# A fused attention and expert kernel: the query's spectrum projected early and copied, the context's multiplied from PSUM, and the aggregate made by halves

## The chip, the cores and the metric

The kernel runs on one core of a Trainium2 chip. The metric is the device time of one execution in microseconds. A core has five engines with a queue each, and an engine works through its own queue strictly in the order written: TensorE (PE, matrix products into PSUM; its weight loads are PEld), VectorE (DVE), ScalarE (ACT), GpSimd (POOL, which cannot read PSUM here and works on SBUF only), and SyncE (SP, which here issues all DMAs). They meet through semaphores: an instruction waits until a counter has reached a value, and whatever stands behind it in its queue waits with it.

## The reference

For each of 32 batches, x and a context are 128 rows by 1024 columns. Four layers follow each other, each on the layer-normalised x and each added to x:

```python
# 1. autocorrelation attention, by FFT over the 128 rows, column by column
qf, kf = fft(layernorm(x)), fft(ctx)
corr = ifft(qf * conj(kf)).real
w, idx = top_k(corr, 9); w = softmax(w)
out = sum_i w[i] * ctx[min(idx[i] + pos, 127)]
# 2. base matrix 1024x1024 with bias, plus 8 low-rank experts of rank 16, top 2
# 3. attention over channels: 8 heads, window of 16 keys and values from ctx
# 4. 4 low-rank experts of rank 16, top 2, without a base matrix
```

The Fourier transforms are products with tables of cosines and sines. A real signal of 128 values has a spectrum of 65 cosines and 63 sines, so one product with a 128 x 128 table gives it, rows 0 to 63 the real and rows 64 to 127 the imaginary parts. The product of the query's spectrum with the conjugate of the context's needs real by real, imaginary by imaginary and the two crossed terms.

## The kernel before

**Stages.** A batch passes three stages, and step i of the main loop runs them for three batches at once. Stage A (functions `a_...`) is layer 1 in PSUM banks `pa` (four banks; `pa_lo` is the first two, `pa_hi` the last two). Stage B (`b_...`) is layer 2 and the keys, values and queries of layer 3, in `pb` (two banks). Stage C (`c_...`) is the attention of layer 3 and layer 4, in `pc` (two banks). Each engine has a function `step(i, live)` that writes out the order of its queue by hand; `live(n)` says that the stage with lag n has a batch. There are 32 batches and no unrolling beyond that: the same order repeats every step, once fill and drain are left out.

**Stage A around the change.** `a_context` (line 495 to 497, three fp16 products per half, since the context is kept as a high and a low half) puts the context's spectrum into `pa_lo`. `a_query` (line 486) puts the spectrum of the normalised x into `pa_hi`, in fp32. ScalarE copies the context's spectrum out: `a_values` makes `v_im` (the spectrum with its two 64-row halves exchanged, two copies) and `v_re` (as it is, one copy). VectorE's `a_product` multiplies the query's spectrum, read from PSUM, by both (lines 1059 and 1061: `c2` lies in `rest`, `c1` in `xn_a`). `a_corr` (lines 523 and 524) turns the two products into the correlation, in `pa_lo`; VectorE finds the nine largest (`a_top`, `a_ninth`). `a_context_long` projects the context with two other tables into `pa_hi`, n = 0 and 1; ScalarE's `a_values_long` copies them into `v_re` and `v_im`. Later the weights are transposed (line 545) and projected (`a_weights`, line 486), VectorE makes four products (`a_products`, line 1104), GpSimd adds them in pairs (`a_sum`, line 1419: n = 0 into `rest`, n = 1 into `prob`), and `a_aggregate` (line 561) multiplies the sums by two tables and accumulates in `pa_lo`. `a_residual` (line 1112) adds x; it signals `x1_out`.

**What stands near it.** Stage B: `b_norm` (line 1020), `variance` (1024), GpSimd's `root` (1392 to 1397) and `b_norm_rows` (line 1037) make `xn_b`, which TensorE transposes (`rows_to_features`, line 575, pb); ScalarE and VectorE split it into halves (776, 1130); `b_router` is line 591 and the base projection line 602, ending with lines 608 to 610; VectorE's line 1138 takes its result. `b_queries` is TensorE's line 486 into pb, ScalarE's 863 and VectorE's 1146 (`sc`). `b_query_blocks` (ScalarE's line 876, GpSimd's 1445) spread the queries into `q_diag`; `c_scores` on TensorE (649, 655 to 657) waits for the first half of them with g = 0. Stage C: `xn_c` lies in `p_hl`, is transposed by line 575 (pc), copied by ScalarE's `c_features` (776, `sc_t`), multiplied by `c_router` (689); `gates` makes `mid_hl`; `c_mid` (695) transposes it, ScalarE's `experts_mid` copies it (`mid_t`), `c_delta` is lines 702 and 703, and VectorE's `c_result` (line 1258) takes it by halves. VectorE's `c_scores` is line 1216 and `c_subtract` line 1226. SP's `place_values` (line 439) copies the transposed values into `v_diag` with DMAs.

## Time and profile before

| what | value |
|---|---|
| median of 3 runs | 1845.26 us (1844.0 to 1845.53) |
| profiled execution, own time | 1846.75 us |
| its span, first to last instruction | 1845.0 us |
| TensorE busy | 1704.8 us, 92% |
| VectorE busy | 1567.8 us, 85% |
| ScalarE busy | 1130.9 us, 61% |
| GpSimd busy | 892.9 us, 48% |

Times of rows are microseconds from the start of the span. In the timeline each row has the start, the length from the first start to the last end, the engine, the line, the operation with its output and inputs, how many instructions it merges, and in brackets how long the engine was idle in front of it and what ended that. Instructions of one engine overlap by a little, TensorE's by more: the distance from start to start is what one costs in a row of them, the length is what a waiting engine sees. Tiles appear under the name of the memory that they share: `even_words` holds `xt_h` and `xt_l`, `sc` the queries, `sc_t` the transposed `xn_c`, `xn_a` also `wt` and `c1`.

### The profile page before, as it was taken

The page shows a single profiled execution, that of the slowest core. Times are in us where ns is not written, and L with a number is a line of the kernel's source. Part 1 is how long each engine was busy: PE and PEld are TensorE (multiplying, and loading weights), DVE is VectorE, ACT ScalarE, POOL GpSimd, SP SyncE. Part 2 cuts the span into 40 slices and gives each one's busy share as a digit, 9 for nine tenths or more (in the row PEclk, how much of TensorE's full clock was granted, in tenths as well). Part 3 has the DMA queues.
Part 4 walks back from the last instruction along what each step waited for, and adds up shares of the span by engine and source line. Part 5 has one row for each costly group of instructions (what it writes and reads, how often), then busy time and mean ns, then how long its engine had stood idle before and what let it go on. Part 6 is the DMA issues. An engine that isn't in the chain of part 4 may idle for free.

```text
span 1845.0 us, 48106 instructions
## 1 busy us (share of the span) xinstructions
PE 1704.8 (92%) x19296; PEld 1082.1 (59%) x19296; DVE 1567.8 (85%) x4726; ACT 1130.9 (61%) x1929; POOL 892.9 (48%) x869
## 2 busy tenths in 40 slices
PE   4689999999999999999999999999999999999975
PEld 2356566666556666556666655666665566666553
DVE  6778898889889888988888988988898898888853
ACT  5257656666656665665666666666566566667542
POOL 2345544455554545554455555454555545455432
PEclk7899999999999999999999999999999999999995
DMA  6033322343332233332233343223433322333220
GB/s 217 28 58 70 58 49 48 56 70 70 69 46 48 50 68 70 70 59 51 49 53 69 70 70 52 50 51 59 70 70 59 55 48 50 70 70 59 24 36 24
DMA packets 549359, 111.37 MB, mean 60 GB/s; under 512 B 531088, under 2 KB 531344, under 8 KB 548624
## 3 DMA queue, kind: packets, MB, share of 16 engines
q1 hardware_dynamic: 549136, 108.30, 31.5%
q8 instruction: 152, 2.49, 0.6%
q14 instruction: 71, 0.58, 0.1%
HBM read 57.94 MB, written 16.78 MB: 40 GB/s over the span
## 4 chain that ended last, share of the span: by engine, by line
PE 57%; DVE 20%; ACT 10%; POOL 7%; issue 6%; DMA 0%; DVEq 0%; SPq 0%; POOLq 0%; ACTq 0%
PE pb L602 18%; PE pc L677 8%; ACT q_diag L876 6%; PE pa L561 4%; POOL prob L1419 4%; PE pa L523 3%; ACT v_im L776 3%; PE pa L495 3%; PE pa L524 3%; PE pa L496 3%; PE pa L497 3%; PE pb L591 3%; DVE rows_c L1248 2%; DVE x_c L1138 2%; POOL rest L1419 2%
## 5 line engine op out<-in xcount | busy, mean ns | idle before, releaser
L602 PE MATMUL pb<-w_base_h,even_words 128*128 128x512 f16 x1024 | 324.8, 379 | 0.0
L1426 POOL TENSOR_TENSOR p_hl<-sc,p_hl 128x512 f16<-128x512 f32 x128 | 164.3, 1284 | 220.5 <-ACT p_hl L776 220.5
L1453 POOL TENSOR_TENSOR sc<-sc,sc_rec 128x512 f32<-128x512 f32 x128 | 134.1, 1048 | 262.0 <-DVE sc_rec L1235 262.0
L876 ACT ACTIVATE q_diag<-sc,own 128x512 f32<-128x512 f32 x384 | 244.3, 710 | 3.1 <-DVE sc L1146 3.1
L602 PE MATMUL pb<-w_base_l,even_words 128*128 128x512 f16 x512 | 193.9, 379 | 0.0
L486 PE MATMUL pa<-xn_a,tab 128*128 128x512 f32 x384 | 181.3, 609 | 3.8 <-ACT xn_a L776 3.8
L677 PEld LDWEIGHTS pc<-sc_t,v_diag 128*128 128x128 f16 x6144 | 170.2, 97 | 20.6 <-DVE sc_t L1242 5.9
L677 PE MATMUL pc<-sc_t,v_diag 128*128 128x32 f16 x6144 | 173.9, 177 | 5.5 <-DVE sc_t L1242 5.5
L655 PE MATMUL pc<-k_h,q_diag 128*128 128x32 f16 x2048 | 168.8, 177 | 0.0
L656 PE MATMUL pc<-k_l,q_diag 128*128 128x32 f16 x2048 | 168.3, 177 | 0.0
L657 PE MATMUL pc<-k_h,q_diag 128*128 128x32 f16 x2048 | 168.3, 177 | 0.0
L656 PEld LDWEIGHTS pc<-k_l,q_diag 128*128 128x128 f16 x2048 | 158.5, 97 | 15.6 <-issue 0.8
L602 PEld LDWEIGHTS pb<-w_base_h,even_words 128*128 128x128 f16 x1024 | 99.8, 97 | 113.7
L655 PEld LDWEIGHTS pc<-k_h,q_diag 128*128 128x128 f16 x2048 | 160.9, 97 | 7.9
L776 ACT ACTIVATE v_im<-pa 64x1024 f32<-64x1024 f32 (+1 forms) x96 | 97.9, 1020 | 100.3 <-PE pa L497 98.8
L657 PEld LDWEIGHTS pc<-k_h,q_diag 128*128 128x128 f16 x2048 | 158.2, 97 | 0.0
L776 ACT ACTIVATE rows_c<-pc 64x256 f32<-64x256 f32 x256 | 96.0, 375 | 95.5 <-PE pc L677 92.4
L1216 DVE TENSOR_REDUCE sc_max<-pc 128x16 f32<-128x512 f32 x128 | 84.5, 660 | 76.9 <-PE pc L657 76.9
L776 ACT ACTIVATE p_hl<-sc 128x512 f16<-128x512 f32 x128 | 100.9, 788 | 55.5 <-POOL sc L1453 51.9
L495 PE MATMUL pa<-ctx_hl,w_ctx_h 128*128 128x512 f16 x320 | 121.5, 380 | 13.8 <-POOL ctx_hl L1413 11.0
L1445 POOL TENSOR_TENSOR q_diag<-sc,own 128x512 f32<-128x512 f32 x128 | 129.2, 1044 | 5.5 <-DVE sc L1146 5.5
L1431 POOL TENSOR_TENSOR prob<-prob,rec_w 128x1024 f32<-128x1024 f32 x32 | 62.6, 1957 | 122.4 <-DVE rec_w L1094 122.4
(165 smaller groups left out, 4649.5 us busy)
## 6 DMA issues: line engine op xcount, KB each, us to landing
x_a<-in_x SPq DMA_DIRECT2D x32, 512.0 KB, 5.5
x_res<-in_ctx_in SPq DMA_DIRECT2D x32, 512.0 KB, 5.5
x_res<-in_x SPq DMA_DIRECT2D x32, 512.0 KB, 3.7
v_diag<-even_words SPq DMA_DIRECT2D x128, 128.0 KB, 4.9
v_diag<-p_hl SPq DMA_DIRECT2D x128, 128.0 KB, 4.9
out<-rows_c SPq DMA_DIRECT2D x32, 512.0 KB, 2.6
v_diag<-in_base_w SPq DMA_DIRECT2D x4, 1024.0 KB, 9.9
q_diag<-in_ra SPq DMA_DIRECT2D x1, 544.0 KB, 13.8
```

Source lines behind the costliest of these rows:

```text
L486: last = mm(place[:, n + h, :], lhsT, moving[:, h * HALF:(h + 1) * HALF], start=True, stop=True)
L495: mm(pa[:, n + h, :], w_ctx_h[:, table, :], high[:, cols], start=True, stop=False)
L602: mm(pb[:, h, :], rows[:, cols], weights[:, j, h * HALF:(h + 1) * HALF], start=(j == 0 and m == 0), stop=False)
L655: mm(place, q_halves[:, blk, :, HI], k_h[:, keys], start=False, stop=False)
L656: mm(place, q_halves[:, blk, :, HI], k_l[:, keys], start=False, stop=False)
L657: last = mm(place, q_halves[:, blk, :, LO], k_h[:, keys], start=False, stop=(i == GB - 1))
L677: last = mm(place, v_halves[:, blk % 2 * NBLK // 2 + blk // 2, :, v_part], p_halves[:, g % 2, i, :, p_part], start=(m == 0), stop=(m == 2))
L776: return nc.scalar.activation(dst, src, ACT.Copy)
L876: nc.scalar.activation(q_diag[:, blocks, head * QB:(head + 1) * QB], q_hl.rearrange("p (n t) -> p n t", t=QB)[:, blocks], ACT.Copy, scale= ...
L1426: g_.tensor_tensor(part[:, :, :, LO], sc[:, g % 2, :, :], part[:, :, :, HI], ALU.subtract)\
L1445: g_.tensor_tensor(q_diag[:, blocks, head * QB:(head + 1) * QB], q_hl.rearrange("p (n t) -> p n t", t=QB)[:, blocks], own[:, head:head + 1 ...
L1453: g_.tensor_tensor(sc[:, g % 2, :, :], sc[:, g % 2, :, :], sc_rec[:, blocks].unsqueeze(2).to_broadcast([P, GB, KEYS]), ALU.mult)\
```

## The change

TensorE: `a_query` moves from behind `c_scores(0)` to in front of the aggregate of the batch before; `a_context_long(0)` moves from between the two halves of the correlation to right behind `a_context`; `c_router` waits for each half of its input where it needs it. The aggregate is made by column halves: both products of one half, then both of the other. ScalarE: the copies are made of the query's spectrum in `pa_hi`, not of the context's, and stand further up in the queue, the two crossed ones in front of `experts_mid(1)` and the straight one behind it; `b_queries` moves in front of `c_features`, and the first two query blocks in front of `experts_exp(1)`. VectorE: the products read the context's spectrum from `pa_lo`; `a_product` moves in front of `b_norm_rows`, which moves in front of `c_scores(0)`; `b_queries` moves in front of `b_values(1)`; the residual is added by halves. GpSimd: the two sums are made by halves, four instructions instead of two. One table changes its sign, since the roles of the two spectra are exchanged.

```diff
-    corr_2 = np.concatenate([sin, -sin])
+    corr_2 = np.concatenate([-sin, sin])
...
-        sum_w = signal("sum_w", 2)
-        mm_agg = signal("mm_agg")
-        x1_out = signal("x1_out")
+        sum_w = signal("sum_w", 4)
+        mm_agg = signal("mm_agg", 2)
+        x1_out = signal("x1_out", 2)
...
             def a_context_long(b, n):
                 if n == 0:
-                    pe.wait_ge(prod_q.sem, prod_q.after(b))
-                    pe.wait_ge(prod_q2.sem, prod_q2.after(b))
+                    pe.wait_ge(v_out.sem, v_out.after(b))
...
-            def a_aggregate(b, n):
-                pe.wait_ge(sum_w.sem, sum_w.after(b, n + 1))
-                for h in range(2):
-                    last = mm(pa[:, h, :], tab[:, [AGG_RE, AGG_IM][n], :],
-                              [agg_re, agg_im][n][:, h * HALF:(h + 1) * HALF], start=(n == 0), stop=(n == 1))
-                if n == 1:
-                    last.then_inc(mm_agg.sem, 1)
+            def a_aggregate(b, h):
+                cols = slice(h * HALF, (h + 1) * HALF)
+                pe.wait_ge(sum_w.sem, sum_w.after(b, 2 * h + 1))
+                mm(pa[:, h, :], tab[:, AGG_RE, :], agg_re[:, cols], start=True, stop=False)
+                pe.wait_ge(sum_w.sem, sum_w.after(b, 2 * h + 2))
+                mm(pa[:, h, :], tab[:, AGG_IM, :], agg_im[:, cols], start=False, stop=True)\
+                    .then_inc(mm_agg.sem, 1)
...
             def c_router(b):
-                pe.wait_ge(xt_out[1].sem, xt_out[1].after(b))
                 for j in range(KT):
+                    if j % 4 == 0:
+                        pe.wait_ge(xt_out[1].sem, xt_out[1].after(b, j // 4 + 1))
...
                     c_router(i - 3)
+                if live(0):
+                    a_query(i)
                 if live(1):
                     a_aggregate(i - 1, 0)
                     a_aggregate(i - 1, 1)
...
                     a_context(i)
+                    a_context_long(i, 0)
                 if live(2):
                     c_scores(i - 2, 0)
-                if live(0):
-                    a_query(i)
                 if live(1):
                     rows_to_features(i - 1, 0, 1, xn_b, pb)
                 if live(2):
                     c_scores(i - 2, 1)
                 if live(0):
                     a_corr(i, 0)
-                    a_context_long(i, 0)
                     a_corr(i, 1)
...
-            def a_values(b):
-                act.wait_ge(mm_ctx.sem, mm_ctx.after(b))
+            def a_query_crossed(b):
+                act.wait_ge(mm_q.sem, mm_q.after(b))
                 if not first(b):
-                    act.wait_ge(sum_w.sem, sum_w.after(b - 1, 1))
+                    act.wait_ge(sum_w.sem, sum_w.after(b - 1, 3))
                 for half in range(2):
...
-                    copy(v_im[rows, :], pa_lo[other, :]).then_inc(v_out.sem, 1)
+                    copy(v_im[rows, :], pa[other, 2:4, :].rearrange("p n t -> p (n t)")).then_inc(v_out.sem, 1)
+
+            def a_query_same(b):
+                act.wait_ge(mm_q.sem, mm_q.after(b))
                 if not first(b):
                     act.wait_ge(sum_w.sem, sum_w.after(b - 1))
-                copy(v_re[:, :], pa_lo).then_inc(v_out.sem, 1)
+                copy(v_re[:, :], pa_hi).then_inc(v_out.sem, 1)
...
                     a_norm_rows(i)
+                if live(2):
+                    b_queries(i - 2)
                 if live(3):
                     c_features(i - 3, 0)
                     c_features(i - 3, 1)
                 if live(2):
-                    b_queries(i - 2)
-                if live(3):
-                    experts_exp(i - 3, 1, pc, E1)
-                if live(2):
                     b_query_blocks(i - 2, 0, 0)
                     b_query_blocks(i - 2, 5, 0)
+                if live(3):
+                    experts_exp(i - 3, 1, pc, E1)
+                if live(0):
+                    a_query_crossed(i)
+                if live(3):
+                    experts_mid(i - 3, 1)
+                if live(0):
+                    a_query_same(i)
+                if live(2):
                     b_query_blocks(i - 2, 1, 0)
-                if live(3):
-                    experts_mid(i - 3, 1)
-                if live(2):
                     b_query_blocks(i - 2, 3, 0)
...
-                if live(0):
-                    a_values(i)
...
             def a_product(b):
...
-                dve.wait_ge(mm_q.sem, mm_q.after(b))
+                dve.wait_ge(mm_ctx.sem, mm_ctx.after(b))
...
-                v.tensor_tensor(c2, pa_hi, v_im[:, :], ALU.mult).then_inc(prod_q2.sem, 1)
+                v.tensor_tensor(c2, pa_lo, v_im[:, :], ALU.mult).then_inc(prod_q2.sem, 1)
...
-                v.tensor_tensor(c1[:, :], pa_hi, v_re[:, :], ALU.mult).then_inc(prod_q.sem, 1)
+                v.tensor_tensor(c1[:, :], pa_lo, v_re[:, :], ALU.mult).then_inc(prod_q.sem, 1)
...
             def a_residual(b):
-                dve.wait_ge(mm_agg.sem, mm_agg.after(b))
...
-                v.tensor_tensor(x_b[:, :], pa_lo, x_res[:, :], ALU.add).then_inc(x1_out.sem, 1)
+                for h in range(2):
+                    cols = slice(h * HALF, (h + 1) * HALF)
+                    dve.wait_ge(mm_agg.sem, mm_agg.after(b, h + 1))
+                    v.tensor_tensor(x_b[:, cols], pa[:, h, :], x_res[:, cols], ALU.add).then_inc(x1_out.sem, 1)
...
+                    b_queries(i - 1)
                     b_values(i - 1, 1)
-                    b_queries(i - 1)
...
-                if live(1):
-                    c_scores(i - 1, 0)
-                if live(0):
-                    b_norm_rows(i, 1)
-                if live(1):
-                    c_subtract(i - 1, 0)
                 if live(-1):
                     a_product(i + 1)
+                if live(0):
+                    b_norm_rows(i, 1)
+                if live(1):
+                    c_scores(i - 1, 0)
+                if live(1):
+                    c_subtract(i - 1, 0)
...
-            def a_sum(b, n):
-                pool.wait_ge(prod_w.sem, prod_w.after(b, n + 3))
-                g_.tensor_tensor([agg_re, agg_im][n], [agg_re, agg_im][n], [v_im, v_re][n][:, :],
-                                 [ALU.add, ALU.subtract][n]).then_inc(sum_w.sem, 1)
+            def a_sum(b, h):
+                cols = slice(h * HALF, (h + 1) * HALF)
+                pool.wait_ge(prod_w.sem, prod_w.after(b, 3))
+                g_.tensor_tensor(agg_re[:, cols], agg_re[:, cols], v_im[:, cols], ALU.add).then_inc(sum_w.sem, 1)
+                pool.wait_ge(prod_w.sem, prod_w.after(b))
+                g_.tensor_tensor(agg_im[:, cols], agg_im[:, cols], v_re[:, cols], ALU.subtract)\
+                    .then_inc(sum_w.sem, 1)
```

## Rows read from the trace of the kernel before

**Rows 1.** The page: busy time, share of the span and instructions of each engine.

```profile
PE 1704.8 (92%) x19296; PEld 1082.1 (59%) x19296; DVE 1567.8 (85%) x4726; ACT 1130.9 (61%) x1929; POOL 892.9 (48%) x869
```

**Rows 2.** Windows: length, busy us (instructions) of PE, PEld, DVE, ACT, POOL, granted clock, DMA.

```profile
98.81:154.37 55.56, 49.72 (x572) 30.80 (x571) 42.98 (x127) 32.19 (x54) 25.85 (x25) 0.94 0.32 49
154.37:1730.16 1575.79, 1521.56 (x17489) 969.30 (x17488) 1391.86 (x4261) 1011.57 (x1739) 800.00 (x783) 1.00 0.33 59
```

**Rows 3.** Timeline of TensorE, 975 to 1002: start, length, line, operands, idle before.

```profile
975.45 1.88 PE L486 MATMUL pb<-xn_b,w_att 128*128 128x512 f32 x4
977.52 1.09 PE L575 MATMUL pc<-ident,p_hl 128*128 128x128 f32 x8 [0.19 <-DVE p_hl L1037]
979.36 2.00 PE L689 MATMUL pc<-w_ra,sc_t 128*128 128x68 f32 x16 [0.74 <-ACT sc_t L776]
981.19 1.93 PE L561 MATMUL pa<-rest,tab 128*128 128x512 f32 x4
983.41 1.98 PE L561 MATMUL pa<-prob,tab 128*128 128x512 f32 x4 [0.29 <-POOL prob L1419]
...
985.82 0.39 PE L702 MATMUL pc<-w_b_hh,mid_t 128*128 128x512 f16 x1 [0.37 <-ACT mid_t L776]
...
986.81 0.38 PE L495 MATMUL pa<-ctx_hl,w_ctx_h 128*128 128x512 f16 x1
...
988.10 0.38 PE L649 MATMUL pc<-band_bf,ident_bf 128*128 128x512 bf16 x1
...
989.53 1.96 PE L486 MATMUL pa<-xn_a,tab 128*128 128x512 f32 x4
991.33 1.04 PE L575 MATMUL pb<-ident,xn_b 128*128 128x128 f32 x8
...
994.04 0.49 PE L523 MATMUL pa<-tab,xn_a 128*128 128x128 f32 x2 [0.26 <-DVE xn_a L1061]
...
1001.73 0.22 PE L591 MATMUL pb<-w_ra_h,even_words 128*128 128x136 f16 x1
```

**Rows 4.** Timeline of ScalarE, 975 to 992.

```profile
978.22 1.08 ACT L776 ACTIVATE sc_t<-pc 128x512 f32<-128x512 f32 x2 [1.24 <-PE pc L575]
979.19 1.44 ACT L863 ACTIVATE sc<-pb,bias_att 128x1024 f16<-128x1024 f32 x1
...
985.66 3.78 ACT L876 ACTIVATE q_diag<-sc,own 128x512 f32<-128x512 f32 x6
989.46 2.06 ACT L776 ACTIVATE v_im<-pa 64x1024 f32<-64x1024 f32 x2
```

**Rows 5.** Timeline of GpSimd, 975 to 992.

```profile
978.68 2.36 POOL L1419 TENSOR_TENSOR rest<-rest,v_im 128x1024 f32<-128x1024 f32 x1 [2.81 <-DVE v_im L1104]
```

**Rows 6.** The page: group with count, busy us, mean ns, idle us before.

```profile
L1426 POOL TENSOR_TENSOR p_hl<-sc,p_hl 128x512 f16<-128x512 f32 x128 | 164.3, 1284 | 220.5 <-ACT p_hl L776 220.5
```

**Rows 7.** Timeline of VectorE, 985 to 994.

```profile
985.43 1.23 DVE L1112 TENSOR_TENSOR x_b<-pa,x_res 128x1024 f32<-128x1024 f32 x1 [1.21 <-PE pa L561]
986.89 0.69 DVE L1258 SCALAR_TENSOR_TENSOR rows_c<-pc,rows_c 128x512 f32<-128x512 f32 x1 [0.23 <-PE pc L703]
...
988.82 0.20 DVE L1024 BATCH_NORM_AGGREGATE small<-small 128x2 f32<-128x12 f32 x1
...
989.72 0.69 DVE L1216 TENSOR_REDUCE sc_max<-pc 128x16 f32<-128x512 f32 x1 [0.69 <-PE pc L657]
990.32 0.80 DVE L1037 TENSOR_SCALAR xn_b<-x_b,small 128x1024 f32<-128x1024 f32 x1
...
991.64 1.22 DVE L1059 TENSOR_TENSOR rest<-pa,v_im 128x1024 f32<-128x1024 f32 x1
992.77 1.22 DVE L1061 TENSOR_TENSOR xn_a<-pa,v_re 128x1024 f32<-128x1024 f32 x1
```

**Rows 8.** The page: DMA issues, KB each, us from issue to landing.

```profile
v_diag<-p_hl SPq DMA_DIRECT2D x128, 128.0 KB, 4.9
```

**Rows 9.** Timeline of VectorE, the first batch, 60 to 75.

```profile
66.02 7.38 DVE L1037 TENSOR_SCALAR xn_b<-x_b,small 128x1024 f32<-128x1024 f32 x1 [0.93 <-POOL small L1397]
```

More of the change, by code:

```diff
@@ L984, in step @@
                 if live(2):
-                    b_queries(i - 2)
+                    b_query_blocks(i - 2, 0, 0)
+                    b_query_blocks(i - 2, 5, 0)
                 if live(3):
                     experts_exp(i - 3, 1, pc, E1)
-                if live(2):
-                    b_query_blocks(i - 2, 0, 0)
-                    b_query_blocks(i - 2, 5, 0)
-                    b_query_blocks(i - 2, 1, 0)
+                if live(0):
+                    a_query_crossed(i)
                 if live(3):
                     experts_mid(i - 3, 1)
+                if live(0):
+                    a_query_same(i)
                 if live(2):
+                    b_query_blocks(i - 2, 1, 0)
                     b_query_blocks(i - 2, 3, 0)
@@ L1339, in step @@
                     variance(i, 1)
-                if live(1):
-                    c_scores(i - 1, 0)
+                if live(-1):
+                    a_product(i + 1)
                 if live(0):
@@ L1344, in step @@
                 if live(1):
+                    c_scores(i - 1, 0)
+                if live(1):
                     c_subtract(i - 1, 0)
-                if live(-1):
-                    a_product(i + 1)
                 if live(2):
```

## Prediction

> **What bounds the kernel now.** I read the page first, then the windows, then the timelines of one period engine by engine. TensorE is busy 92% of the span and VectorE 85% [rows 1]. A busy TensorE is not proof, because matmuls overlap, so the question is where it waits. The windows say that from the second to the last batch with all stages (VectorE's line 1138 of batch 1 to that of batch 30) 29 equal periods fill 1575.79 us, 54.3 us each, at a granted clock of 1.00 [rows 2]. So one period has to be read, and its result counted 29 times; fill and drain come on top.
>
> In TensorE's timeline the stretch from `b_router` (1001.73) to the end of the base projection has no wait. All waits lie in the other part [rows 3]: before the transposes of `xn_c` (0.2), before `c_router` (about 0.9: eight transposes from 977.52 are issued in 0.87, c_router starts at 979.36), between the two halves of the aggregate (four passes at 0.43 from 981.19 are issued by 982.91, the next starts at 983.41: 0.5), around `c_mid` (985.13 to 985.82: 0.7, mostly the copy's turn), 0.1 before the context, which waits for the residual, and 0.4 before the correlation at 994.04. The pass of 0.43 comes from four passes in 1.88 whose last lasts 0.59. What precedes the correlation is ScalarE's copies of the context's spectrum (989.46, after six blocks of queries in 3.78) and VectorE's two products (991.64, 992.77) [rows 4, 7].
>
> **The change, part by part.** All times below are for the period of the rows; everything resynchronises on TensorE at the end of the base projection, so the period's start is the same in both kernels.
>
> ScalarE now takes `b_queries` ahead of `c_features`. The projection ends at 975.45+1.88=977.33, so ScalarE starts at 977.37 and lasts 1.44; with the usual 0.1 of overlap the first copy of `xt_c` runs 978.7 to 979.3 where it ran from 978.22 [rows 3, 4]. `c_router` no longer waits for both copies but for the first, so it starts at 979.3: as before (979.36). The two edits cancel. Its 1.83 [rows 3] end at 981.14.
>
> `a_query` moves up to here: 4 passes, 1.75, to 982.89. Its operands are there: ScalarE wrote `xn_a` ahead of the copies of 978.22, and the last product of weights ends some 1.2 after the one that released GpSimd at 978.68 [rows 4, 5]. Where it stood, it took 1.80 (989.53 to 991.33) [rows 3].
>
> Sums: GpSimd starts them at 978.68, 2.36 for a whole one [rows 5]. By halves four take between 4.7 (exactly half each) and 5.1 (each like the dearest operation on 512 columns, 1.28 [rows 6]), so all are ready by 983.4 to 983.8. The first and second are needed at 982.9 and 983.8, the last at 985.5. Neither bound matters: the aggregate is no longer held by a sum, but it is held by the query in front of it. 8 passes from 982.89 end at 986.33, 1.2 later than now (985.13).
>
> `c_mid`, its copy and `c_delta` follow in order: +0.69 gives 987.02 for `c_delta`, which was 985.82. ScalarE is free for `mid_t`: its two crossed copies (1.05 apart, 2.06) start when the query ends, 983.1, and are done at 985.2 [rows 4]. Then it stands idle in front of `mid_t` for 1.5 us, and `a_query_same` (1.0) and the remaining first-half query blocks (4 at 0.61) end at 990.3. TensorE asks for these blocks in `c_scores(0)` at 990.47: hidden, with 0.1 to spare. If late, up to 1 us more would still be hidden behind VectorE (below).
>
> Residual: first half behind the first half of the aggregate, second half at 986.6 to 987.3; it was 985.43 to 986.66 [rows 7]. The context's wait for it vanishes behind `c_delta`, which ends issuing at 987.88. The context (1.29) runs to 989.17, `a_context_long(0)` (1.30, the same six matmuls) to 990.47, `c_scores(0)` (1.43) to 991.90 [rows 3]. Moving the long context takes 1.30 out of the piece behind 994.04.
>
> VectorE is where I see the loss. `c_result(0)` stands behind the residual and waits for `c_delta`: it now starts at 988.09 instead of 986.89. From there to the variance is 1.93, so 990.02 instead of 988.82 [rows 7]. The next in the queue was a reduction and then `b_norm_rows`; now it is `a_product`. It can start at once (context ready at 989.4, copies at 987.9): 990.15, and two products 1.13 apart let `b_norm_rows` start at 992.41 and end at 993.21. TensorE needs that `xn_b` at 991.90. It waits 1.36. Its transposes (0.87) take it to 994.13; meanwhile VectorE reduces the scores from 993.13 (0.60) and subtracts until 994.41 (0.69), and `c_scores(1)` waits for that, to 994.46: another 0.33. With 1.43 it ends at 995.89.
>
> The correlation therefore starts at 995.89 instead of 994.04, +1.85. Behind it stood 7.69 until `b_router` (994.04 to 1001.73), now 6.39 without the long context: 1002.28 instead of 1001.73. **+0.55 us per period, +16.0 us over 29.**
>
> Costed at nothing: VectorE's low half of the queries and its transpose swap places, both still end before `gates`, which starts at the same time. The copies of `v_diag` that SP issues after this transpose come 1.15 later; they land 4.9 after issue [rows 8] and are first asked for by `c_high(0)`, over 12 us later; what is queued behind them on SP is the context's load, wanted in the next period. GpSimd's bias addition waits for `xn_b` and starts 1.9 later, still before the first normalisation of scores. The changed sign in `corr_2` costs nothing. If the covers were gone, the transposes' placing would cost up to its 1.15.
>
> The batches without all stages gain. Step 0: GpSimd's clearing of `v_diag` holds `b_norm_rows` for 7.38 us [rows 9]; the products now run in front of it (-0.6), and the long context is gone from behind it (-1.3). The first interval, 55.56 long [rows 2], has no `c_delta` and no `c_result`: the long context gone (-1.3), and the query inside TensorE's wait for the sums (-1.4, to -3.7 if that also keeps the granted clock, whose mean here is 0.94). The last interval: behind the last sum stand two passes, not four (-0.86). The drain: ScalarE's copy of the queries no longer behind two copies of 1.08 together (taken -0.7, at most -1.1). The start, where all of the query's copies come behind query and context: between nothing and their 3.1, taken +0.4. Sum taken: -6.5, bounds -9 and -3.
>
> Profiled execution: 1846.75 us with a span of 1845.0, 1.5 above the median of 1845.26. +16.0-6.5=+9.5, which on the median gives **1854.8 us**.
>
> **A rule against the trace.** Row: the second product starts 1.13 after the first, which lasts 1.22, and other neighbours overlap alike [rows 7]. The Trainium skill, "VectorE: DVE Perf Modes", section "The DRAIN you can't avoid", says that the next VectorE operation doesn't start until the pipe is empty. By that rule the two products and the normalisation behind them would start 0.09 further apart each, 0.27 a period, and the sum would be 1863 instead of 1855; the trace doesn't agree.
>
> **The rivals.**
> (1) VectorE's queue doesn't bind, and TensorE runs through from `c_scores(0)` into transposes, scores and correlation. It would take a chain to `xn_b` 1.3 us shorter than I count. Then `b_router` starts at about 1000.6, -1.1 a period, -32-6.5: 1807 us. For it: the query now fills 1.0 of idle time that TensorE has between 981 and 986. Against: `c_delta`, 1.2 late, and two products of 2.26 in front of `xn_b` are all durations of rows. It turns to faster than before once the chain is 0.4 shorter than counted (0.15 a period, with the 6.5).
> (2) The two cancel: the chain is 0.2 to 0.45 shorter, say because `c_result` or the reduction overlaps more. 1842 to 1849 us. The change then does nothing that can be measured.
> (3) ScalarE's 1.5 us in front of `mid_t` bind: the first-half query blocks come later than TensorE's `c_scores(0)` by more than the 1.0 that VectorE hides. Each 0.3 beyond costs 9 us: about 1864. It needs ScalarE 1.1 us later than its rows say.
> (4) VectorE's operations do not overlap in the new order: with the two products and the normalisation 0.09 further apart each, +0.27 a period: 1863 us. The row of the products speaks against it.
>
> **Chances and range.** My forecast 0.70, of which 0.06 ends within 0.2%; (1) 0.11; (2) 0.09; (3) and (4) 0.05 each. About 0.2% (3.7 us) is what a measurement of this kernel can tell from no change. So faster 0.11, same 0.06+0.09=0.15, slower 0.64+0.10=0.74. The range: +0.3 to +0.8 a period (every wait on this chain off by a tenth or two) with -9 and -3 gives 1845 to 1866; it takes in (3) and (4) in part and leaves (1) out: 1843 to 1868.
>
> **What would show it.** In the profile after: the wait between the halves of the aggregate gone; `c_delta` about 1.2 us later against line 1138; line 702's wait for `mid_t` unchanged, while ScalarE idles about 1.5 in front of it; a new wait of some 1.4 us of TensorE in front of the transposes of `xn_b` (line 575, pb), released by VectorE's line 1037, in 29 periods; another of 0.3 in front of `c_scores(1)`; no wait in front of the correlation; period 54.9. Wrong would be: `b_norm_rows` done before `c_scores(0)` ends, or a wait in the stretch after `b_router` that was not there.

## The result, and the profile after

| | before | after |
|---|---|---|
| median of 4 runs | 1845.39 us (1844.0 to 1845.8) | 1857.89 us (1856.67 to 1858.04) |
| profiled execution, span | 1845.0 us | 1856.2 us |

The changed kernel is slower: ratio 1.0068, 95% interval 1.005 to 1.0085. Forecast were 1854.8 us, a range of 1843 to 1868, and slower with a chance of 0.74. The step comes out at +12.5 us where +9.5 was worked out.

The page of the kernel after, busy times and the row of the granted clock over 40 slices:

```profile
PE 1697.4 (91%) x19296; PEld 1083.1 (58%) x19296; DVE 1575.8 (85%) x4758; ACT 1128.3 (61%) x1929; POOL 901.0 (49%) x933
...
PEclk8899999999999999999999999999999999999985
```

Against [rows 1] VectorE and GpSimd are busy 8 us more each (the residual and the sums are now made by halves, with more instructions), TensorE 7 us less, and the span grew by 11.2. For TensorE, what was added is waiting.

The windows of the kernel after, cut at VectorE's line 1144 (line 1138 before) of the same batches as [rows 2]. Columns: window, length, busy us of PE, PEld, DVE, ACT, POOL with counts, granted clock, DMA share, GB/s:

```profile
97.98:149.37 51.39, 46.95 (x572) 29.59 (x571) 43.45 (x127) 32.18 (x54) 26.07 (x27) 1.00 0.32 53
149.37:1742.05 1592.68, 1515.64 (x17489) 971.27 (x17488) 1400.71 (x4291) 1008.79 (x1739) 807.32 (x841) 1.00 0.32 59
1742.05:1792.53 50.48, 45.26 (x550) 28.98 (x549) 35.96 (x79) 26.15 (x45) 22.84 (x23) 0.90 0.23 33
1792.53:1856.20 63.67, 35.18 (x458) 23.53 (x456) 27.92 (x70) 23.87 (x43) 15.55 (x18) 0.57 0.20 34
```

The 29 equal periods took 1575.79 us and take 1592.68: +16.89, 0.58 each. The rest of the kernel gained 5.7: the start ends 0.83 earlier (98.81 to 97.98), the first interval is 4.17 shorter (55.56 to 51.39, its granted clock 1.00 instead of 0.94), the last one 0.10 longer (50.38 before), the drain 0.79 shorter (64.46 before). 16.89 − 5.69 = 11.2, the growth of the span.

TensorE's waits in the kernel after. Columns: waiting engine, tile and line, what released it, us in total, times, longest:

```profile
PE pb L574 <- DVE xn_b L1041: 43.1, 32, 7.0
PE pc L689 <- ACT sc_t L776: 20.3, 31, 0.7
...
PE pc L648 <- DVE sc L1232: 12.4, 34, 1.6
```

The first of them is new in the regular periods. One period of the kernel after, that of the same batches as in [rows 3]; its VectorE line 1144 starts at 973.72, where the period of the rows of before has 969.6 for line 1138, so 4.1 is to be taken off for a comparison. TensorE:

```profile
981.62 1.09 PE L574 MATMUL pc<-ident,p_hl 128*128 128x128 f32 x8 [0.20 <-DVE p_hl L1041]
983.37 2.00 PE L689 MATMUL pc<-w_ra,sc_t 128*128 128x68 f32 x16 [0.66 <-ACT sc_t L776]
985.21 1.93 PE L486 MATMUL pa<-xn_a,tab 128*128 128x512 f32 x4
986.98 1.02 PE L560 MATMUL pa<-rest,tab 128*128 128x512 f32 x2
...
990.41 0.22 PE L695 MATMUL pc<-ident_h,mid_hl 128*128 128x128 f16 x1
991.00 0.39 PE L702 MATMUL pc<-w_b_hh,mid_t 128*128 128x512 f16 x1 [0.37 <-ACT mid_t L776]
...
994.46 0.38 PE L648 MATMUL pc<-band_bf,ident_bf 128*128 128x512 bf16 x1
...
997.24 1.09 PE L574 MATMUL pb<-ident,xn_b 128*128 128x128 f32 x8 [1.19 <-DVE xn_b L1041]
998.56 0.39 PE L648 MATMUL pc<-band_bf,ident_bf 128*128 128x512 bf16 x1 [0.23 <-DVE sc L1232]
...
1000.00 0.47 PE L523 MATMUL pa<-tab,xn_a 128*128 128x128 f32 x2
```

VectorE in the same period, from the residual on:

```profile
988.99 0.69 DVE L1118 TENSOR_TENSOR x_b<-pa,x_res 128x512 f32<-128x512 f32 x1 [0.66 <-PE pa L562]
990.61 0.69 DVE L1118 TENSOR_TENSOR x_b<-pa,x_res 128x512 f32<-128x512 f32 x1 [0.93 <-PE pa L562]
992.07 0.69 DVE L1264 SCALAR_TENSOR_TENSOR rows_c<-pc,rows_c 128x512 f32<-128x512 f32 x1 [0.77 <-PE pc L703]
...
994.12 1.21 DVE L1063 TENSOR_TENSOR rest<-pa,v_im 128x1024 f32<-128x1024 f32 x1
995.25 1.22 DVE L1065 TENSOR_TENSOR xn_a<-pa,v_re 128x1024 f32<-128x1024 f32 x1
996.38 0.81 DVE L1041 TENSOR_SCALAR xn_b<-x_b,small 128x1024 f32<-128x1024 f32 x1
997.10 0.68 DVE L1222 TENSOR_REDUCE sc_max<-pc 128x16 f32<-128x512 f32 x1
997.82 0.69 DVE L1232 TENSOR_TENSOR sc<-pc,sc_max 128x512 f32<-128x512 f32 x1
```

Read upwards from the wait of 1.19. TensorE has nothing to do from the end of `c_scores(0)` until `xn_b` exists. `xn_b` (996.38) stands behind two products (994.12), these behind `c_result(0)` and the variance (992.07), and `c_result(0)` behind `c_delta`, which stands behind the query and the aggregate. VectorE has not one gap from 992.07 on: its queue is the bound. The wait in front of the correlation [rows 3] is gone, but the correlation starts 26.28 after the period's line 1144, and started 24.4 after it.

ScalarE has the slack that was forecast, its wait for `c_mid` in front of `mid_t`:

```profile
990.67 0.28 ACT L776 ACTIVATE mid_t<-pc 128x128 f16<-128x128 f16 x1 [1.43 <-PE pc L695]
```

GpSimd, first and last of the four half sums:

```profile
982.77 1.27 POOL L1425 TENSOR_TENSOR rest<-rest,v_im 128x512 f32<-128x512 f32 x1 [2.81 <-DVE v_im L1108]
...
986.48 1.27 POOL L1427 TENSOR_TENSOR prob<-prob,v_re 128x512 f32<-128x512 f32 x1
```

### The profile page after: what moved, and what is told of

Read it like the earlier page. It is cut to its first block, busy times and chain, and to the rows that moved or that the text cites. A ratio compares the mean times of both kernels' runs of the same rounds, so it can differ in the third digit from the quotient of the medians.

```text
span 1856.2 us, 48201 instructions
## 1 busy us (share of the span) xinstructions
PE 1697.4 (91%) x19296; PEld 1083.1 (58%) x19296; DVE 1575.8 (85%) x4758; ACT 1128.3 (61%) x1929; POOL 901.0 (49%) x933
## 4 chain that ended last, share of the span: by engine, by line
PE 80%; DVE 14%; ACT 4%; issue 1%; POOL 1%; DMA 0%; SPq 0%; DVEq 0%; POOLq 0%; ACTq 0%
PE pb L601 18%; PE pa L486 9%; PE pc L676 8%; PE pc L689 3%; PE pa L523 3%; PE pa L524 3%; PE pa L560 3%; PE pc L486 3%; PE pa L562 3%; PE pb L486 3%; PE pb L590 2%; ACT sc L866 2%; PE pa L495 2%; PE pa L496 2%; PE pa L497 2%; DVE xn_a L1065 2%
## 5 line engine op out<-in xcount | busy, mean ns | idle before, releaser
L655 PEld LDWEIGHTS pc<-k_l,q_diag 128*128 128x128 f16 x2048 | 159.1, 97 | 16.2 <-issue 1.9
L486 PEld LDWEIGHTS pa<-xn_a,tab 128*128 128x128 f32 x384 | 72.1, 195 | 107.1 <-issue 91.7
L1425 POOL TENSOR_TENSOR rest<-rest,v_im 128x512 f32<-128x512 f32 x64 | 81.7, 1276 | 90.9 <-DVE v_im L1108 90.9
```

What stands on the lines that cost most here:

```text
L486: last = mm(place[:, n + h, :], lhsT, moving[:, h * HALF:(h + 1) * HALF], start=True, stop=True)
L655: mm(place, q_halves[:, blk, :, HI], k_l[:, keys], start=False, stop=False)
```

## The experiments

Each run has the median of 4 timed executions or more, beside the kernel before on the same chip, and the ratio to it. "Offset" is the time since VectorE's line 1144 (1138) in a regular period; `b_router` has 32.12 before and 32.67 after, and as the stretch behind it is the same in all, a change there is the change of the period. Edits are made to the kernel after, unless it is said.

### Where in VectorE's queue the products stand

The old order of the queue in the changed kernel:

```diff
-    a_product(i+1); b_norm_rows(i,1); c_scores(i-1,0); c_subtract(i-1,0)
+    c_scores(i-1,0); b_norm_rows(i,1); c_subtract(i-1,0); a_product(i+1)
```

> The changed kernel with one part undone: VectorE's queue is again c_scores(0), b_norm_rows, c_subtract(0), a_product. Times are counted from VectorE's line of x_c (b_base) in the same period; in the changed kernel the correlation starts at 26.29. Theory (the loss is the length of VectorE's queue behind the late c_result, whatever its order): the scores of c_scores(0) are ready at 22.45, so b_norm_rows runs 23.1 to 23.9, the transposes start at 23.95 instead of 23.53, the products run last, 24.4 to 26.8, and the correlation starts at 26.8: +0.5 a period, about 1872 us. Rival (the products in front of xn_b are what lost, so the old order gives it back): the transposes no longer wait and the time falls to 1846 us or less.

1876.39 us beside 1847.15, ratio 1.0158 (1.0143 to 1.0173). `b_router` 33.09. TensorE in a period that starts at 983.41, around `xn_b`:

```profile
1007.25 1.09 PE L574 MATMUL pb<-ident,xn_b 128*128 128x128 f32 x8 [1.50 <-DVE xn_b L1041]
...
1010.11 0.49 PE L523 MATMUL pa<-tab,xn_a 128*128 128x128 f32 x2 [0.35 <-DVE xn_a L1065]
```

So the new order of VectorE's queue is not the loss: without it the rest of the change would cost 17 us more. TensorE waits 1.50 in front of the transposes and 0.35 in front of the correlation; in the kernel after it waits 1.19 in front of the transposes and 0.23 in front of `c_scores(1)`. 12 us are the offsets (29 times 0.42); in 8 of the 29 periods `b_router` is at 33.7, which is the clock, below.

`b_norm_rows` in front of everything:

```diff
-    a_product(i+1); b_norm_rows(i,1); c_scores(i-1,0); c_subtract(i-1,0)
+    b_norm_rows(i,1); c_scores(i-1,0); c_subtract(i-1,0); a_product(i+1)
```

> The changed kernel with VectorE's queue b_norm_rows, c_scores(0), c_subtract(0), a_product. Theory: b_norm_rows starts when GpSimd's root is ready, 21.4, and xn_b is ready at 22.25, so TensorE's wait of 1.2 us in front of its transposes is gone, but the products come last and are done at 26.05: the correlation starts at 26.1 instead of 26.29, -0.2 a period, about 1852 us. Rival (the wait for xn_b is the whole loss): -1.2 a period, 1823 us.

1853.3 us, ratio 1.0032 (1.002 to 1.0045). The transposes of `xn_b` (22.36) start 1.61 after `c_scores(0)`, which takes 1.43, so 0.2 is left of their wait, and two others stand behind them, 0.38 and 0.67:

```profile
993.41 1.09 PE L574 MATMUL pb<-ident,xn_b 128*128 128x128 f32 x8
994.89 0.39 PE L648 MATMUL pc<-band_bf,ident_bf 128*128 128x512 bf16 x1 [0.38 <-DVE sc L1232]
...
997.15 0.38 PE L523 MATMUL pa<-tab,xn_a 128*128 128x128 f32 x1 [0.67 <-DVE xn_a L1065]
```

Removing the 1.19 gave 0.17 a period. The largest wait is not what is to be had by removing it: the products, 2.26 of VectorE's time, were only moved behind.

One product in front of `b_norm_rows`, one behind `c_subtract`:

```diff
-    a_product(i+1); b_norm_rows(i,1); c_scores(i-1,0); c_subtract(i-1,0)
+    a_product_crossed(i+1); b_norm_rows(i,1); c_scores(i-1,0); c_subtract(i-1,0); a_product_same(i+1)
```

> The changed kernel with a_product cut in its two instructions: VectorE's queue is crossed product, b_norm_rows, c_scores(0), c_subtract(0), straight product. Theory: the crossed product fills the wait for GpSimd's root (20.4 to 21.6), xn_b is ready at 22.35 when TensorE needs it at 22.3, the subtraction is done at 23.8, the straight product at 24.9, and the correlation follows c_scores(1) without a wait at 25.3: -1.0 a period, about 1829 us, faster than the kernel before. Rival (the loss is the query in front of the aggregate, and VectorE's order moves little): 1850 us or more.

1826.38 us, ratio 0.9888 (0.9874 to 0.9903). The transposes start at 22.39, 0.2 behind the end of `c_scores(0)`, `c_scores(1)` waits 0.36, and the correlation finds both products ready at 25.28: the second was made during `c_scores(1)`. `b_router` is at 31.66. The same instructions in another order take 31 us off: with the early query in its place, the loss hangs on the order of these five entries. This decides against the rival, by which VectorE's order moves little. It does not say that the early query is free: `c_delta` is as late as in the kernel after (17.28).

### What delays VectorE

`c_result(0)` waits 0.77 for `c_delta` and holds the norm and variance of layer 1's result behind it. Moved behind both:

```diff
-    c_result(i-2,0); b_norm(i,1,x1_out); variance(i,1)
+    b_norm(i,1,x1_out); variance(i,1); c_result(i-2,0)
```

> The changed kernel with VectorE's c_result(0) moved behind b_norm and variance. Theory: the statistics of x1 no longer wait for c_delta; they start when the residual ends (17.6 instead of 18.95), the products start when the context's spectrum is ready, 19.75 instead of 20.41, xn_b is ready at 22.8 and the correlation starts at 25.6: -0.65 a period, about 1839 us. Rival (c_result has to precede, since c_scores(0) waits for the bank that it reads): c_scores(0) starts later than 20.85 and the time stays within 4 us of 1858 or rises.

1834.11 us beside 1846.9, ratio 0.9931 (0.9916 to 0.9945). Products at 19.65 (20.41 after), `b_router` at 31.93: the 0.77 of waiting came back, but for 0.03.

ScalarE's and VectorE's swaps of the queries taken back (`c_features` ahead of `b_queries`, `b_values(1)` ahead of `b_queries`, `experts_exp` and the crossed copies ahead of the first blocks):

```diff
-    b_queries(i-2); c_features(i-3,0..1); b_query_blocks(0), (5); experts_exp; a_query_crossed
+    c_features(i-3,0..1); b_queries(i-2); experts_exp; a_query_crossed; b_query_blocks(0), (5)
```

> The changed kernel with ScalarE's c_features again in front of b_queries, experts_exp in front of the first two query blocks, and VectorE's b_values(1) again in front of b_queries; c_router keeps its wait by halves. Theory: the two edits cancelled, and with this one undone c_router starts 0.45 us earlier, and with it the query, the aggregate, c_delta, c_result and the correlation: -0.45 a period, about 1845 us. Rival (ScalarE's query blocks, now later, bind c_scores(0)): c_scores(0) waits for q_diag, and the time stays within 4 us of 1858.

1849.11 us, ratio 1.0008 (0.9998 to 1.0017), which can't be told from the kernel before. `c_router` runs at 9.24 instead of 9.65 and `c_delta` at 16.92 instead of 17.28; `b_router` at 32.30, and in three periods at 33.4. These three, the clock again, are 3.3 of the 4.1 us that the run lies above the 1845 expected; the gain was 0.37 a period instead of 0.45. Of the two edits that the prediction called cancelling, the one on ScalarE costs the 0.4 a period that the one on `c_router` had earned.

Whole sums again (two instructions of 1024 columns; the aggregate by products, the residual by halves):

```diff
-    a_sum(b, h): both sums of 512 columns
+    a_sum(b, n): one sum of 1024 columns
```

> The changed kernel with GpSimd's two sums whole again and the aggregate in the old order (both halves of the first sum, then both of the second); the residual still by halves. Theory: the query in front of the aggregate already hides the sums, which by halves take 4.9 us and whole 4.7, so all periods stay as they are (correlation at 26.29) and only the last interval loses up to 0.6 us: 1858 to 1859 us. Rival (the halves brought the gain of the aggregate, or their four instructions cost): more than 4 us from 1858.

1859.53 us beside 1846.9, ratio 1.007 (1.0053 to 1.0086). The regular periods don't change, `b_router` stays at 32.67. In this kernel the query in front of the aggregate covers all four sums, whatever their size.

### The halves without the rest

The kernel before with the sums, the aggregate and the residual by halves, and nothing else of the change:

```diff
-    a_sum(b, n); a_aggregate(b, n); a_residual(b)            # kernel before
+    a_sum(b, h); a_aggregate(b, h); a_residual(b) by halves  # everything else as before
```

> The kernel before with one part of the change alone: GpSimd's sums, the aggregate and the residual by halves. Theory: without a query in front the last half sum is ready at 14.0 and the aggregate is issued by 15.0 instead of 15.5; c_delta, residual, context, scores and products follow 0.5 earlier, and the correlation starts at 23.9 instead of 24.42: -0.5 a period, about 1832 us. So this part would have gained, and the early query took its gain. Rival (the copies of the context's spectrum on ScalarE bind the products, so an earlier aggregate is worth nothing): within 4 us of 1846.

1825.57 us beside 1845.58, ratio 0.9888 (0.9872 to 0.9905): 20 us faster. TensorE in a period that starts at 957.45:

```profile
969.02 1.07 PE L561 MATMUL pa<-rest,tab 128*128 128x512 f32 x2
969.93 1.02 PE L563 MATMUL pa<-prob,tab 128*128 128x512 f32 x2
...
971.65 1.02 PE L563 MATMUL pa<-prob,tab 128*128 128x512 f32 x2
972.51 0.22 PE L695 MATMUL pc<-ident_h,mid_hl 128*128 128x128 f16 x1
```

The wait of 0.29 for the second sum [rows 3] is gone, `c_mid` is at 15.05 instead of 15.61, and the 0.55 arrives whole at `b_router`: 31.54, 0.58 less. This part gained 20 us, so what the change does besides costs 32: 1857.89 − 1825.57, with the kernels before 0.2 apart. The whole change with split products has the same ratio, 0.9888: in that order, what it does beside the halves neither gains nor costs.

### Where on TensorE's path time counts

The query's projection made twice, where it stands now:

```diff
-    project(pa, 2, xn_a, FWD)
+    project(pa, 2, xn_a, FWD); project(pa, 2, xn_a, FWD)
```

> The changed kernel with a_query made twice at its new place, 1.72 us more of TensorE in front of the aggregate; nothing else changes. Theory (whatever stands in front of the aggregate delays c_delta, c_result and with them VectorE's queue and the correlation, one for one): c_delta at 19.0 instead of 17.28, the correlation at 28.0 instead of 26.29, b_router at 34.4: +1.72 a period, 1908 to 1912 us. Rival (TensorE's later waits, 1.2 in front of xn_b's transposes and 0.5 in front of c_scores(1), absorb work wherever it stands): +0.1 to +0.5 a period, at most 1873 us.

1913.13 us beside 1845.95, ratio 1.0365 (1.035 to 1.0381). The doubled product and what follows in a period that starts at 1006.52:

```profile
1018.01 3.65 PE L486 MATMUL pa<-xn_a,tab 128*128 128x512 f32 x8
...
1031.76 1.09 PE L575 MATMUL pb<-ident,xn_b 128*128 128x128 f32 x8 [1.19 <-DVE xn_b L1042]
```

`b_router` is at 34.39: 1.72 of TensorE's time in this place costs 1.72, and TensorE waits the same 1.19 behind it. The whole chain is later.

The long context's projection made twice, where it stands now:

```diff
-    project_ctx(2, b % 2, CTX_RE)
+    project_ctx(2, b % 2, CTX_RE); project_ctx(2, b % 2, CTX_RE)
```

> The changed kernel with a_context_long(0) made twice, 1.29 us more of TensorE behind c_delta; nothing else changes. Theory (behind c_delta TensorE waits for VectorE anyway): c_scores(0) ends 1.29 later, at 23.57, just when xn_b is there, only its reduction moves, from 23.4 to 23.8, and the correlation starts at 26.7 instead of 26.29: +0.4 a period, about 1869 us. Rival (TensorE's work counts in full everywhere, for it is the busiest engine): +1.29 a period, 1895 us or more.

1867.53 us, ratio 1.0116 (1.0099 to 1.0133). 1.29 more of TensorE's time, and `b_router` is at 32.96: 0.29 a period. The transposes of `xn_b` stay at 23.52, since the 1.29 fill the wait of 1.19 and what was left beside it. What is paid comes one step on: VectorE's reduction now waits 0.20 for the later `c_scores(0)`, and the wait for `c_subtract` behind it has grown from 0.23 to 0.52:

```profile
1004.02 0.39 PE L650 MATMUL pc<-band_bf,ident_bf 128*128 128x512 bf16 x1 [0.52 <-DVE sc L1234]
```

These two runs are the core of the case: the same engine, eight microseconds apart in one period, pays for added time in full in the first place and for less than a quarter of it in the second.

### The query in another place, which went wrong

The query between `c_mid` and `c_delta`, in the wait for `mid_t`; on ScalarE `mid_t` first, then the crossed copies:

```diff
-    a_query(i); a_aggregate(i-1,0..1); c_mid(i-3); c_delta(i-3)
+    a_aggregate(i-1,0..1); c_mid(i-3); a_query(i); c_delta(i-3)
```

> The changed kernel with TensorE's a_query not in front of the aggregate but between c_mid and c_delta, and ScalarE's experts_mid in front of the crossed copies. Theory (the query in front delays the aggregate, c_delta and VectorE's queue): the aggregate follows c_router and is held by the last half sum (14.0), the query fills the wait for mid_t, c_delta starts at 16.9 instead of 17.28; the copies of the query are done at 20.15 instead of 18.2 and just hold a_context_long(0), and the correlation starts at 25.9 instead of 26.29: 1846 us. Rival (the copies, now the last thing needed, bind): a_product waits for ScalarE and the correlation starts at 26.3 or later, 1857 us or more.

1884.24 us beside 1845.58, ratio 1.0207 (1.0191 to 1.0222), the worst kernel but one, where 1846 was expected. `c_delta` came 0.43 earlier, as expected. ScalarE in a period that starts at 930.42:

```profile
947.48 2.06 ACT L777 ACTIVATE v_im<-pa 64x1024 f32<-64x1024 f32 x2 [1.50 <-PE pa L486]
949.56 1.02 ACT L777 ACTIVATE v_re<-pa 128x1024 f32<-128x1024 f32 x1
950.48 6.22 ACT L880 ACTIVATE q_diag<-sc,own 128x512 f32<-128x512 f32 x10
```

And TensorE:

```profile
950.64 0.39 PE L495 MATMUL pa<-ctx_hl,w_ctx_h 128*128 128x512 f16 x1 [1.04 <-ACT v_re L777]
...
953.08 0.39 PE L648 MATMUL pc<-band_bf,ident_bf 128*128 128x512 bf16 x1 [0.97 <-ACT q_diag L880]
```

The crossed copies start 3.6 later than in the kernel after (17.06 instead of 13.46) and the straight one 2.0 later (19.14 instead of 17.12). `a_context_long(0)` overwrites what they read and waits for them, and `c_scores(0)` waits for query blocks that stand behind them in ScalarE's queue. The copies are done at 20.16, where my theory had 20.15. What it left out are these blocks: `c_scores(0)` starts at 22.66, 1.9 later than in the kernel after. The rival had the time right (1857 or more, the correlation at 26.3 or later; it starts at 27.22), but not its mechanism: `a_product` does not wait for ScalarE here, its first product starts at 19.97, 0.44 earlier than in the kernel after. The late copies act on TensorE, and the blocks, which neither named, add their own 0.97. It is the cover of which the prediction says "hidden, with 0.1 to spare": here the spare is used up and the price shown.

### Versions that are faster

The split products and the old order of ScalarE's and VectorE's queries together (both edits as shown above):

> The split products (e3) together with ScalarE's features first (e4). Theory: their causes are different places of the same chain, 0.4 and 1.0 a period, and they add: the correlation starts at 24.85, about 1815 us. Rival (another chain takes over, such as the query blocks for c_scores(0) at 20.4): 1822 us or more.

1817.3 us, ratio 0.9841 (0.9826 to 0.9856), `b_router` 31.30: the two gains add (29 times 1.37 is 40; 41 below the kernel after).

That, with `c_result(0)` late, the second product also in front of `c_scores(0)`, the features' second half in front of the search for the largest values, and the first half of the correlation in front of `c_scores(1)`:

```diff
     # VectorE
+    b_norm; variance; c_result(i-2,0)
+    a_product_crossed; b_norm_rows; a_product_same; c_scores(i-1,0); c_subtract(i-1,0)
+    b_features(i,0); b_features(i,1); a_top(i+1,0)
     # TensorE
-    c_scores(i-2,1); a_corr(i,0); a_corr(i,1)
+    a_corr(i,0); c_scores(i-2,1); a_corr(i,1)
```

> e7, and c_result(0) late as in e6, both products around b_norm_rows and in front of c_scores(0), TensorE's first half of the correlation in front of c_scores(1), VectorE's b_features(1) in front of a_top(0). Theory: the first half of the correlation fills the wait for c_subtract(0); TensorE runs from the context to b_router without a wait, b_router at about 30.5 instead of 32.67: 1795 us. Rival (the wait moves to b_router, for VectorE now finishes the low half of the features later): b_router waits for VectorE and the time is 1805 us or more.

1793.32 us beside 1846.9, ratio 0.9712 (0.9697 to 0.9726). It beats both kernels, the one before by 53.6 us. TensorE in a period that starts at 939.99:

```profile
960.38 0.38 PE L648 MATMUL pc<-band_bf,ident_bf 128*128 128x512 bf16 x1
...
961.81 1.07 PE L574 MATMUL pb<-ident,xn_b 128*128 128x128 f32 x8
962.72 0.39 PE L523 MATMUL pa<-tab,xn_a 128*128 128x128 f32 x2
...
964.51 0.38 PE L648 MATMUL pc<-band_bf,ident_bf 128*128 128x512 bf16 x1
```

From `c_scores(0)` on TensorE has no wait: the half of the correlation covers the reduction and subtraction that `c_scores(1)` needs. `b_router` is at 30.53.

## Why the prediction was right

**The bound.** TensorE waits only in a stretch of each period, and VectorE's queue sets the end of it: right. The new wait is 1.19, 32 times, released by `xn_b`, against a forecast of some 1.4 in 29 periods; the second is 0.23 against 0.3; the one in front of the correlation is gone.

**The steps of a period,** as offsets: aggregate 13.26 (forecast 13.26), `c_delta` 17.28 (17.39), `c_result(0)` 18.36 (18.46), the products 20.41 (20.52), the transposes of `xn_b` 23.52 (23.63), the correlation 26.28 (26.26), `b_router` 32.67 (32.65). So +0.56 a period where +0.55 was worked out. Two steps are off by 0.1, in opposite directions, and that the forecast of `b_router` is right to 0.02 is in part luck. `c_mid` is 1.09 late and not 1.2, and all that follows is 0.1 earlier than forecast, up to the transposes of `xn_b`. Then VectorE's subtraction of the scores starts 0.72 after the reduction (997.10, 997.82), where the prediction had 0.60. In the kernel before the normalisation stood between the two (0.60 from the reduction to it [rows 7]); in the new order the subtraction stands directly behind the reduction whose result it reads, and that gives the 0.1 back. The offsets agree by steps, but the runs say what hangs on what: the query's 1.7 in front is paid in full (the query made twice), less 0.56 that the halves earn (the halves alone) and 0.07 by which `c_router` is earlier (9.66 for 9.73): that is `c_mid`'s 1.09.

**The edits costed at nothing** were right in sum. The ScalarE swap and `c_router`'s earlier start cancel, and separately the earlier start is worth 0.49 (9.24 with the swaps taken back, 9.73 before) and the swap costs 0.42 (9.66 with both). The half sums are near their upper bound, 1.27 each and 1.24 apart, 4.98 in all, and nothing waits for them (whole sums). ScalarE's idle time in front of `mid_t` is 1.43 (1.5); rival (3) did not come, but the query in the other place shows that it is real.

**The rivals.** (1) and (2), a chain shorter than counted, fell: up to `xn_b` it was 0.1 shorter where 0.2 was needed, and the subtraction took that back. What (1) describes, TensorE running from `c_scores(0)` to the correlation with next to no wait, is nearly made by splitting the products; its `b_router` is at 31.66, 0.7 above that of rival (1) (1000.6 in a period that starts at 969.6), of which 0.56 are the 0.2 and 0.36 of waiting that are left. (4) asked for products and normalisation further apart. Behind the row of 1.13 before [rows 7] stand now 1.13 and 1.13 (994.12, 995.25, 996.38) at lengths of 1.21 and 1.22. The rule quoted from the Trainium skill, "VectorE: DVE Perf Modes", section "The DRAIN you can't avoid", doesn't describe this and would have given 1863; the same section adds that an operation which is not held starts earlier, and the rows agree with that sentence.

**The sizes that were off.** 3.1 us are missing between 1854.8 and 1857.89. (a) The 29 periods: 16.9 instead of 16.0. 29 times 0.56 is 16.2, and one period is 1.1 longer than the others, by the clock, below; one of before was 0.3 longer than its neighbours. (b) What lies around them: −5.7 instead of −6.5. The first interval gained 4.17 with the clock at 1.00 throughout; in the sum of 6.5 stood 3.4 for it, the 1.3 of the long context and 2.1 of the 1.4 to 3.7 for the query. The halves alone, with query and long context where they were, take 2.7 off this interval (52.86, clock 0.97), so how much of the 4.17 belongs to the two terms of the sum is open. The start gained 0.83 (taken 1.5). The drain gained 0.79 (0.7), at a granted clock of 0.57 instead of 0.66, so the agreement says little. The last interval lost 0.10, where −0.86 was taken, and this is the one term of the wrong sign. Its `c_mid` did come 0.6 earlier than with whole sums (15.05 against 15.67 in the run with whole sums), but the granted clock of the interval is 0.90, and was 0.97 before. The run with the long context made twice has the same instructions in this interval, a clock of 0.97 there and a length of 49.25, which is 1.1 below that of before. So the gain is there at the clock of before; that it was the clock that took it in the kernel after rests on these comparisons, no run isolates it. (c) 1.2 us: before's profiled execution was above its median by 1.4, after's by 0.15. The 0.1 that is left is the median of before, which now has four runs (1845.39 for 1845.26).

## What to carry to other kernels

An instruction's price depends on whether a chain that ends in another engine's queue passes through its place: read the wait that ends last and follow it upwards, then ask for each edit whether it stands above or below that wait. Here 1.7 us above cost 1.7, and 1.3 below cost 0.3. A change made of many parts hides its own good ones, so take it apart: its halves alone are worth −20 us, the rest +32, and the order of five entries in one queue decides another 50 (1876.4 against 1826.4).

## What was not expected of the hardware

TensorE's granted clock fell inside a regular period, where TensorE works nearly without a stop. In the kernel after this happens in one period of 29, `b_router` at 33.77 instead of 32.67. Its windows, before, at and after the place:

```profile
719.00:723.00 4.00, 2.63 (x58) 2.17 (x56) 3.97 (x6) 3.46 (x6) 1.80 (x2) 1.00 0.26 102
723.00:726.40 3.40, 3.35 (x56) 3.07 (x57) 2.93 (x6) 2.12 (x4) 2.17 (x2) 0.51 0.39 154
726.40:730.00 3.60, 3.60 (x49) 3.47 (x48) 2.87 (x16) 1.64 (x3) 1.27 (x1) 0.98 0.02 5
```

The granted clock is 0.51 of 2.4 GHz, the lower of the two levels (1.2), for the 3.4 us behind TensorE's two new waits. TensorE there:

```profile
721.73 1.09 PE L574 MATMUL pb<-ident,xn_b 128*128 128x128 f32 x8 [1.19 <-DVE xn_b L1041]
723.05 0.60 PE L648 MATMUL pc<-band_bf,ident_bf 128*128 128x512 bf16 x1 [0.23 <-DVE sc L1232]
...
725.34 0.63 PE L524 MATMUL pa<-tab,rest 128*128 128x128 f32 x2
```

The first matmul of `c_scores(1)` takes 0.60 instead of 0.39, the pair of the correlation 0.63 instead of 0.39. With the old order of VectorE's queue, where the wait is 1.50, the same fall shows in 8 of 29 periods, one of them with 0.57 in this window:

```profile
841.00:845.00 4.00, 4.00 (x64) 3.66 (x63) 3.97 (x7) 1.75 (x4) 2.11 (x1) 0.57 0.02 5
```

It costs 0.6 to 1.1 us each time. In the traces five kernels have a wait of 1.19 or 1.50 for `xn_b` in every regular period, and each of them has the fall in some of the 29: the kernel after and the one with whole sums in one, the one with the query made twice in two, the one with the swaps taken back in three (every tenth), the one with the old order in eight (every fourth). The other periods of these kernels have the same waits and keep their clock. No regular period of the other kernels shows it: their wait for `xn_b` is 0.46 (`c_result(0)` late) or less, and the one with the query behind `c_mid` waits 1.04, 0.97 and 0.59 in three other places. So the fall goes with the wait for `xn_b` of this size; that the wait causes it is not shown, and what singles out a period, at equal distances in two of the kernels, is open.
